# Batched adapter product and FFN on one core: first product's matmuls alternated between 512 and 256 columns

### What does this kernel compute?

```python
# x: (8, 256, 1024); ids: (8,); weight: (8, 1024, 1024)
w = weight[ids]
y = einsum('bsi,boi->bso', x, w)                     # first product
y_flat = y.reshape(-1, H)
logits = y_flat @ gate_w.T + expert_bias             # 4 experts
one_hot = jax.nn.one_hot(argmax(logits, -1), 4)
base_out = einsum('bth,oh->bto', y, W_up)            # second product
z = einsum('nh,erh->ner', y_flat, lora_A)            # rank 8
d = einsum('ner,ehr->neh', z, lora_B) * SCALE
delta = einsum('neh,ne->nh', d, one_hot)
return x + base_out + delta
```

### What does the change do?

In the first product the two matmuls of a step are issued together, one step of the depth after the other. Before, they were issued for two steps at a time: first both of 512 columns, then both of 256. The sequence of lengths in a pair of steps was 512, 512, 256, 256 and becomes 512, 256, 512, 256. The second products are unchanged.

```diff
                         if c == 0 and k % XK == 0:
                             pe.wait_ge(x_ready, b * XQ + k // XK + 1)
-                        if k % 2 == 0:
-                            for i in (k, k + 1):
-                                pe.matmul(ps_y[c % 2][:, :], w_hi[:, n % RING, i * P:(i + 1) * P], x_hilo[:, :, i, :],
-                                          start=(i == 0), stop=False)
-                            for i in (k, k + 1):
-                                last = pe.matmul(ps_y[c % 2][:, S:2 * S], w_lo[:, n % RAWS, i * P:(i + 1) * P],
-                                                 x_hilo[:, 0, i, :], start=False, stop=(i == KC - 1))
+                        cols = slice(k * P, (k + 1) * P)
+                        pe.matmul(ps_y[c % 2][:, :], w_hi[:, n % RING, cols], x_hilo[:, :, k, :],
+                                  start=(k == 0), stop=False)
+                        last = pe.matmul(ps_y[c % 2][:, S:2 * S], w_lo[:, n % RAWS, cols], x_hilo[:, 0, k, :],
+                                         start=False, stop=(k == KC - 1))
                     last.then_inc(block_done, 1)
```

### What did one profiled run look like?

The page is one execution under the profiler, slowest core; times in us unless marked ns, Lnnn a source line. Parts: engine busy times, 40 slices in busy tenths (PEclk is TensorE's granted clock), DMA queues, the critical chain, the costliest instruction groups (busy, mean ns, idle before and its releaser), DMA issues.

```text
span 368.2 us, 5924 instructions
## 1 busy us (share of the span) xinstructions
PE 363.0 (99%) x2180; PEld 324.6 (88%) x2180; DVE 270.6 (74%) x535; ACT 157.5 (43%) x315; POOL 1.3 (0%) x11
## 2 busy tenths in 40 slices
PE   7999999999999999999999999999999999999996
PEld 6888988899888998889988898888988899888995
DVE  4878858799478999678856788567984788856772
ACT  4667624645137533456025551155413553144300
POOL 0000000000000000000000000000000000000000
PEclk9999999999999999999999999999999999999999
DMA  7999984971079620786026750476404961160002
GB/s 251 394 399 287 407 336 173 339 231 58 0 268 360 210 78 2 245 324 231 0 116 233 258 196 2 169 279 196 158 0 182 333 211 77 51 235 0 3 0 114
DMA packets 20108, 68.16 MB, mean 185 GB/s; under 512 B 2288, under 2 KB 2416, under 8 KB 20080
## 3 DMA queue, kind: packets, MB, share of 16 engines
q1 hardware_dynamic: 19792, 66.74, 50.3%
q10 hardware_dynamic: 288, 1.05, 0.8%
HBM read 59.39 MB, written 8.39 MB: 184 GB/s over the span
## 4 chain that ended last, share of the span: by engine, by line
PE 98%; DVE 1%; issue 1%
PE ps_y L770 32%; PE ps_y L773 16%; PE ps_u L781 13%; PE ps_v L781 8%; PE ps_p L781 5%; PE ps_u L789 3%; PE ps_u L787 3%; PE ps_u L791 3%; PE ps_p L787 2%; PE ps_p L789 2%; PE ps_p L791 2%; PE ps_y L751 2%; PE ps_v L787 2%; PE ps_v L791 1%; PE ps_v L789 1%
## 5 line engine op out<-in xcount | busy, mean ns | idle before, releaser
L770 PE MATMUL ps_y<-x_hilo,w_hi 128*128 128x512 f32 x512 | 160.8, 395 | 0.0
L773 PEld LDWEIGHTS ps_y<-x_hilo,w_lo 128*128 128x128 f32 x512 | 96.2, 188 | 22.7
L773 PE MATMUL ps_y<-x_hilo,w_lo 128*128 128x256 f32 x512 | 100.6, 278 | 0.0
L500 DVE TENSOR_TENSOR w_lo<-w_raw,w_hi 128x512 fp32r<-128x512 f32 x126 | 81.3, 688 | 13.0 <-ACT w_hi L364 12.2
L770 PEld LDWEIGHTS ps_y<-x_hilo,w_hi 128*128 128x128 f32 x512 | 78.5, 189 | 0.7 <-DVE w_lo L493 0.2
L364 ACT CAST w_hi<-w_raw 128x512 fp32r<-128x512 f32 x126 | 71.8, 623 | 1.1 <-DMA w_raw<-w_dram 1.0
L379 ACT COPY small<-ps_y 128x256 f32<-128x256 f32 x64 | 23.9, 373 | 105.5 <-PE ps_y L773 105.5
L551 DVE TENSOR_TENSOR y_raw<-ps_y,small 128x256 f32<-128x256 f32 x64 | 27.1, 424 | 46.9 <-ACT small L379 46.8
L781 PE MATMUL ps_u<-wide_hi,y_parts 128*128 128x256 f32 (+1 forms) x256 | 47.2, 288 | 0.0
L781 PEld LDWEIGHTS ps_u<-wide_hi,y_parts 128*128 128x128 f32 x256 | 39.4, 188 | 1.4
L387 ACT CAST zT<-ps_y 128x128 fp32r<-128x128 f32 x16 | 3.5, 270 | 76.0 <-PE ps_y L797 76.0
(11 more groups left out here) (89 smaller groups left out, 379.4 us busy)
## 6 DMA issues: line engine op xcount, KB each, us to landing
w_raw<-w_dram SPq DMA_DIRECT2D x64, 512.0 KB, 4.2
rows<-x_dram SPq DMA_DIRECT2D x16, 512.0 KB, 5.2
out_dram<-rows SPq DMA_DIRECT2D x15, 512.0 KB, 2.7
x_raw<-xT_dram SPq DMA_DIRECT2D x14, 512.0 KB, 4.9
wide_raw<-w_up_dram SPq DMA_DIRECT2D x4, 512.0 KB, 11.5
thin_raw<-w_up_dram SPq DMA_DIRECT2D x4, 512.0 KB, 12.4
wide_stage<-w_up_dram SPq DMA_DIRECT2D x4, 512.0 KB, 14.1
thin_stage<-w_up_dram SPq DMA_DIRECT2D x4, 512.0 KB, 9.0
```

The costliest lines, as they stand in the source:

```text
L500: dve.tensor_tensor(w_lo[:, n % RAWS, part], w_raw[:, n % RAWS, part], w_hi[:, n % RING, part].bitcast(F32), ALU.subtract).then_inc(w_read ...
L770: pe.matmul(ps_y[c % 2][:, :], w_hi[:, n % RING, i * P:(i + 1) * P], x_hilo[:, :, i, :], start=(i == 0), stop=False)
L773: last = pe.matmul(ps_y[c % 2][:, S:2 * S], w_lo[:, n % RAWS, i * P:(i + 1) * P], x_hilo[:, 0, i, :], start=False, stop=(i == KC - 1))
```

### How fast was the old version?

| | before |
|---|---|
| median of 3 runs | 369.96 us (369.92 to 370.21) |
| profiled execution, its own time | 369.94 us |
| its span in the profile | 368.2 us |
| TensorE matmul (PE) busy | 363.0 us, 99%, 2180 matmuls |
| TensorE weight load (PEld) busy | 324.6 us, 88%, 2180 loads |
| VectorE (DVE) busy | 270.6 us, 74% |
| ScalarE (ACT) busy | 157.5 us, 43% |
| mean granted TensorE clock | 1.00 of full speed |

### What happened to the run time?

Change in run time: +0.62%.

| | before | after |
|---|---|---|
| median | 369.94 us (369.86 to 370.21, 4 runs) | 372.33 us (372.12 to 372.69, 4 runs) |
| span of the profiled execution | 368.2 us | 370.3 us |

The kernel became slower by 0.62%: the ratio to the kernel before is 1.0062, with a 95% interval of 1.005 to 1.0074. That is 2.4 us, and outside the predicted range.

The account below looks back on a forecast made before the run. The prediction took TensorE to bound the kernel throughout. With the same columns streamed and no matmul, load or wait removed, its terms summed to 0 +- about 2 ns a matmul, giving 370.2 us, between 369.2 and 371.8 us.

Parts of the forecast that it names:

- the slower side: Whole kernel: a slower time, chance 0.28, most strongly from a small price of each change of length in the first product.
- The step that failed: First product: weight loads already hide, and short spaces each behind a long one are no harder, so about 0 added.
- the sum: First product: net effect of the new order on matmul pitch, claimed as 0 +- about 2 ns a matmul.
- Its rival: First product: two more length changes in each of 256 groups cost 1.0 to 1.5 us, about 371.3 us; slower 0.28.
- Its zero: First product: 512 and 256 columns take about 235 and 115 ns, nearly in proportion, so columns streamed set the time.

### Why was the prediction wrong?

**What it had right.** It said that TensorE's pitch alone sets the time, that the change adds no instruction and moves no wait, and that the slower side would come from the mixing of lengths. The profile after has TensorE on 96% of the chain with the same 2180 matmuls, and the time is found between matmul starts. Nothing else moved much: the second products changed by 0.01 us each.

**The step that failed.** It argued that a weight load already hides under the matmul before it, that each 256-column matmul now stands behind a long one, and that the new order is therefore no harder than the old one. So it set the sum to 0, within 2 ns a matmul, with 370.2 us as the time. In fact the blocks of batch entries 1 to 7 went from 2787 to 2827 ns, 2.5 ns a matmul over 896 matmuls, 2.2 us in all; the kernel took 372.33 us against 369.94. The argument looked at the order inside one pair of steps; the cost came from a pace that is set where a first product begins and then holds for all its blocks.

**Its rival was mis-sized, and of the wrong form.** It priced two more changes of length in a group of four at 4 to 6 ns, 1.0 to 1.5 us in all, because a pair of 256 and 292 columns in the second product takes about 0.25 us and its columns, at 115 ns for 256, only 0.246 us. A group rose by 10 ns in seven of eight entries, so 2.2 us. But there is no fixed price of a change: with all 512-column matmuls of a block ahead of all 256-column ones, two changes instead of the old order's eight, a block took 2793 ns, more than the old order's 2787. And the fully alternated order itself, with sixteen changes, took 2773 ns a block in batch entry 0 from its fourth block on. Nor does the pair of 256 and 292 columns show a price: it takes 252.2 ns, less than the 255.0 ns of its columns with the 13.3 ns a matmul that rows of one length have beside them.

**Its zero was misplaced.** It read 235 and 115 ns as time nearly in proportion to the columns. Matmuls of one length in a row took 226.7 ns for 512 columns and 120 ns for 256. The difference is one cycle of 2.4 GHz a column, at the granted clock of 1.00; the columns are then 213.3 and 106.7 ns, which leaves the same 13.3 ns for both. A block of eight and eight is 2773 ns by this measure, and the old order had only 14 ns a block above it. The alternated order at its best won just these 14 ns, which over 64 blocks would be 0.9 us, and at its worst lost 40.

The Trainium skill, TensorE: Matmul & The Clock Gate, "Wait — 56ns, not 53.3ns?", states a pitch of columns / 2.4 GHz plus a fixed 2.5 ns at the full clock; this case's traces agree with the form for rows of one length, a part beside the columns that is the same for 256 and 512, but measured 13.3 ns for it, with fp32r operands and a weight load for every matmul, and the measurement decides. Alternated 256 and 292 columns had (252.2 - 228.3) / 2 = 12 ns.

**The main cause.** Alternating 512 and 256 columns settles at one of two paces, and the changed kernel falls into the slower in seven of eight first products, at 40 ns a block over the old order: 7 x 0.316 = 2.2 us of the 2.4 us lost. The pitches, from one matmul's start to the next, are 230 and 117 ns in one, three pairs in 1040 ns, and 240 120 236 114 232 118 in the other, three pairs in 1060 ns. In batch entries 1 to 7, whose first products show no wait of TensorE, the pace is settled in the first matmuls and then kept through all eight blocks. The proof is that the same loop changed its pace with nothing but one extra short matmul in front of it. With extra matmuls of 32 columns (entries 1 and 2) and 320 columns (entries 3 to 7) all seven ran at 2773 ns a block and the kernel took 370.63 us. With 64 and 256 columns, as many instructions and fewer columns, all seven ran at 2827 ns and the kernel took 373.7 us. Of these 3.1 us, 2.8 are in the seven first products, 0.415 us each in entries 1 and 2 and 0.385 us each in the others; most of the rest is in entry 0 at the kernel's start, where TensorE waited longer. In a kernel with a different extra length in each entry, 32 and 320 columns gave 2773 ns and 64, 96, 128, 192 and 256 gave 2827 ns, so the pace is not tied to a batch entry, its data, or the transfers beside it. In entry 0 the pace also turned behind a wait: in the kernel with 32 and 320 columns that entry, without an extra matmul, began at 2774 ns a block, TensorE waited before the third block (353 ns between two starts where 113 were usual), and from the fourth block on it took 2827 ns.

**Why the old order did not suffer.** With 512, 512, 256, 256 every entry settled at 2787 ns a block, and still did with the extra matmuls of 32 and 320 columns, where the kernel took 371.41 us. It has one pace in all that was tried, between the two of the alternated order. The change gave up a steady pace for one that depends on what ran before, and in this kernel the matmuls that end a second product led into the slow one all seven times.

**What stays open.** The runs show that the rhythm depends on history, not what in TensorE holds it. Where TensorE does not wait, the record of a weight load begins within 6 ns of the preceding matmul's start in both paces, so it does not tell them apart. That a 256-column matmul is simply too short for the load beside it is ruled out as the whole cause: with steps of 448 and 320 columns, both longer, a pair still took 350 ns, 3 ns over its columns and fixed parts. Why just 32 and 320 columns turn the pace was not settled. All orders wrote both matmuls of a step into the same PSUM bank, so whether that plays a part is not known. An entry that reaches the fast pace without paying for an extra matmul was not tried; with its seven extra matmuls the fast kernel was no faster than the kernel before, ratio 1.0008 (0.9999 to 1.0018).

### What carries over to other kernels?

Where TensorE is the whole chain and never waits, compare the pitch of matmuls with that of like matmuls in a row, one for each length. The distance (here 14 ns a block of 2787) says about how much reordering can win; it is no strict bound, as pairs of 256 and 292 columns ran 3 ns below such a line. A mixed order can have more than one steady pace, so read the pitch in each repeat of the stage, not in one place, and try a changed entry before blaming the order. A price read from one mix of lengths doesn't carry over to another.

### What did the hardware show unexpectedly?

A rhythm of 1040 or 1060 ns for three pairs held for 22 us of a first product, across block boundaries and the semaphore checks at steps 0 and 4. In the changed kernel it came back to the nanosecond in seven batch entries (22,600 ns for each first product), and within a first product it turned only once in the traces, in an entry 0 and behind a wait. In entry 0, behind the start of the kernel with its waits, the same code ran at 2773 ns a block in the profiled execution of the changed kernel and at 2827 ns in that with the seven different lengths.

After a group of eight 256-column matmuls the next five of 512 columns took 233, 236, 228, 232 and 231 ns before they were back at 227: part of what mixing with short matmuls costs stands in the long ones behind them, so the row of one line doesn't show what that line costs.
